# Expert blocks of a mixture-of-experts layer: ScalarE and VectorE take the block two ahead before the next block's gelus

### What is the reference?

```python
xt = padded_tokens.reshape(E, cap, H)
fc1 = jax.nn.gelu(jnp.einsum('ech,ehf->ecf', xt, moe_w1))
fc2 = jnp.einsum('ecf,efh->ech', fc1, moe_w2).reshape(T, H)
weighted = fc2 * padded_probs[:, None]
moe_out = jnp.zeros((N, H), hidden_states.dtype).at[padded_tid].add(weighted)
```

### Which lines change?

ScalarE now makes all four features of block m+2 and its half of w1h, and then the eight gelus of block m+1. VectorE makes xl of block m+2, then its w1h and w1l, and then the four hl of block m+1. The instructions themselves, their count, TensorE's order and the loads are as before.

```diff
@@ ScalarE
             for m in range(1, NBLK):
-                feature = features(m + 2) if m + 2 < NBLK else iter(())
+                if m + 2 < NBLK:
+                    for _ in features(m + 2):
+                        pass
+                    w1_high_part(m + 2)
                 if m + 1 < NBLK:
                     for f in range(FC):
                         gelu(m + 1, f)
-                        next(feature, None)
-                        if f == 1 and m + 2 < NBLK:
-                            w1_high_part(m + 2)
                     w2_high_part(m + 1)
@@ VectorE
                 if m + 1 < NBLK:
                     settle_rows(m + 1)
                     next(plan, None)
-                    for f in range(FC - 1):
-                        h_rest(m + 1, f)
-                        next(plan, None)
                 if m + 2 < NBLK:
+                    x_rest(m + 2)
+                    next(plan, None)
                     for c in range(PIECES):
                         w1_rest(m + 2, c)
                     next(plan, None)
-                    x_rest(m + 2)
-                    next(plan, None)
                 if m + 1 < NBLK:
-                    h_rest(m + 1, FC - 1)
-                    next(plan, None)
+                    for f in range(FC):
+                        h_rest(m + 1, f)
+                        next(plan, None)
                     w2_rest(m + 1)
                     next(plan, None)
                 scale(m)
```

### What does the profiler show before the change?

How to read it: one execution, slowest core, us unless ns; L and a number is a source line. 1 busy time by engine, 2 the same in 40 slices (tenths; PEclk the granted TensorE clock), 3 DMA queues, 4 the chain that set the end, 5 groups by cost and what they waited for, 6 DMA issues and landing times. The chain is left out here.

```text
span 1159.3 us, 25041 instructions
## 1 busy us (share of the span) xinstructions
PE 1089.0 (94%) x8034; PEld 996.0 (86%) x8036; DVE 922.5 (80%) x2311; ACT 810.5 (70%) x1840; POOL 536.9 (46%) x504
## 2 busy tenths in 40 slices
PE   7899999999999899999999988899999999999995
PEld 4799999999999678878787777789989888888995
DVE  6667877877877589999999987987777777778673
ACT  2467776767776579888888886567667667766761
POOL 0021222212212233487878766688655444544546
PEclk9999999999999989999999999899999999999998
DMA  8533443533522213355445574689687667666764
GB/s 306 117 99 96 146 124 115 157 113 115 155 78 79 73 41 99 102 153 159 150 147 159 153 234 154 171 214 217 173 198 193 171 177 187 181 164 161 192 137 66
DMA packets 119019, 171.82 MB, mean 148 GB/s; under 512 B 14508, under 2 KB 90188, under 8 KB 118860
## 3 DMA queue, kind: packets, MB, share of 16 engines
q1 hardware_dynamic: 92300, 136.00, 37.9%
q0 software_dynamic: 26592, 34.24, 15.4%
HBM read 104.04 MB, written 67.97 MB: 148 GB/s over the span
## 5 line engine op out<-in xcount | busy, mean ns | idle before, releaser
L1465 POOL DMA_INDIRECT out_rows<-y,row x142 | 229.4, 1616 | 180.0 <-DVE y L2119 144.6
L2012 DVE TENSOR_TENSOR hl<-h,hh 128x512 fp32r<-128x512 f32 (+1 forms) x156 | 99.7, 642 | 86.8 <-ACT h L1680 84.6
L182 PE MATMUL gh<-w2h,hh 128*128 128x256 f32 x568 | 161.4, 284 | 2.6 <-issue 2.6
L183 PE MATMUL gh<-w2l,hh 128*128 128x256 f32 x568 | 161.5, 284 | 0.0
L184 PE MATMUL gh<-w2h,hl 128*128 128x256 f32 x568 | 161.4, 284 | 0.0
L1679 ACT ACTIVATE hh<-gw 128x512 fp32r<-128x512 f32 (+1 forms) x78 | 44.0, 564 | 130.9 <-issue 127.7
L1435 POOL DMA_INDIRECT slot_rows<-kept,slot x104 | 106.6, 1025 | 28.8 <-issue 28.8
L182 PEld LDWEIGHTS gh<-w2h,hh 128*128 128x128 f32 x568 | 109.6, 193 | 3.9 <-issue 2.7
L183 PEld LDWEIGHTS gh<-w2l,hh 128*128 128x128 f32 x568 | 109.6, 193 | 1.2
L184 PEld LDWEIGHTS gh<-w2h,hl 128*128 128x128 f32 x568 | 109.7, 193 | 0.0
L941 POOL TENSOR_TENSOR layer_low<-whole,layer_high 128x528 fp32r<-128x528 f32 x32 | 41.7, 1324 | 127.2 <-ACT layer_high L859 127.2
(11 more groups left out here) (392 smaller groups left out, 3896.0 us busy)
## 6 DMA issues: line engine op xcount, KB each, us to landing
w1e<-in_moe_w SPq DMA_DIRECT2D x39, 512.0 KB
w2e<-in_moe_w SPq DMA_DIRECT2D x39, 512.0 KB, 3.3
xr<-slot_rows SPq DMA_DIRECT2D x32, 532.0 KB, 5.6
xg<-x_rows SPq DMA_DIRECT2D x62, 260.0 KB, 2.9
x_rows<-x SPq DMA_DIRECT2D x32, 264.0 KB, 2.9
xT<-in_xT SPq DMA_DIRECT2D x32, 256.0 KB, 2.8
x<-in_x SPq DMA_DIRECT2D x32, 256.0 KB, 3.3
out_rows<-res SPq DMA_DIRECT2D x64, 128.0 KB, 2.4
```

The costliest lines, as they stand in the source:

```text
L182: nc.tensor.matmul(out, at_a(ah), at_b(bh), start=first, stop=False, skip_group_check=True)
L183: nc.tensor.matmul(out, at_a(ah), at_b(bl), start=False, stop=False, skip_group_check=True)
L1465: g.indirect_dma_start(out=out, out_offset=bass.IndirectOffsetOnAxis(ap=row[m % NR][:, t:t + 1], axis=0), in_=y[m % 2][:, t, :], in_offset ...
L2012: v.tensor_tensor(hl[m % 2][:, f, 0:n], h[:, f, 0:n], hh[m % 2][:, f, 0:n].bitcast(F32), ALU.subtract).then_inc(hl_did, 1)
```

### How fast was the old version?

| | before |
|---|---|
| median of three runs | 1160.66 us (1159.48 to 1166.03) |
| the profiled execution | 1161.09 us, span 1159.3 us |
| PE (TensorE matmul) busy | 1089.0 us, 94% |
| PEld (TensorE weight load) busy | 996.0 us, 86% |
| DVE (VectorE) busy | 922.5 us, 80% |
| ACT (ScalarE) busy | 810.5 us, 70% |
| POOL (GpSimd) busy | 536.9 us, 46% |
| mean granted TensorE clock | 0.981 |

### What was expected?

TensorE was taken to bound the expert blocks. Waits of 7.5 us, perhaps 0.15 us for each of 12, and 1 to 2 us from 735 to 870 us were summed to about 9.5 us: 1151.0 us, range 1145.5 to 1157.0.

### Did it help?

Faster: a run takes 0.87% less time than it did.

| | before | after |
|---|---|---|
| median of 20 runs | 1162.52 us | 1153.72 us |
| range of the runs | 1156.77 to 1168.53 us | 1144.89 to 1164.02 us |
| the profiled execution's span | 1159.3 us | 1151.4 us |

The ratio is 0.9913, with a 95% interval of 0.9893 to 0.9934: the kernel is 0.9% faster, some 10 us by the ratio and 8.8 us by the medians. One run of the changed kernel, the longest at 1164.02 us, counts as a slow one and is left out of the ratio.

The account below looks back on a forecast made before the run.

Parts of the forecast that it names:

- two kinds of idle time: TensorE's waits from 870 to 1065 us: 4.7 us before first layers and 2.8 us before turns, six times each.
- one step: Features, xl and w1l go early into each round, while ScalarE waits 2.25 us before the first gelu; both waits go.
- 7.5 us of listed waits: TensorE's waits before first layers and turns, 870 to 1065 us, where short blocks are mixed in; all 7.5 us should go.
- 0.15 us for each of these 12 waits: Perhaps 0.15 us more gained per TensorE wait from 870 to 1065 us, as the pipeline fills again.
- 1 to 2 us of TensorE's idle time: Part counted as gain from TensorE's 4.2 us idle at 735 to 870 us; the first blocks' loads keep some.
- The feared price: Gelus and hl come later by some 2.5 us in each round; expected to stay hidden, with over 2 us left.
- The strongest case against: Later gelus keep banks; TensorE waits 0.5 us before some 35 first layers, costing 17 us: about 1170 us. Slower by over 0.5%: 0.05.
- 11.5 us for such a block: TensorE's time per long block, 368 matmuls being 4.6 blocks, against 7.9 us of ScalarE and 8.9 us of VectorE.

### Why was the prediction right?

**What bounds each round.** The prediction said that TensorE bounds the long blocks, where nothing is to be won, and that the gain is two kinds of idle time of TensorE among the short blocks: one for xl, the rest of the features of the block two ahead, and one for the last feature, before the turns of the next block. That held. It did not say which rounds those are, a round being the time from the start of one first layer to the start of the next. The main cause of the measured 0.9% is the seven rounds in which the second layer is that of a short block. TensorE then has 8.7 us of work between two first layers (9.05 us where the turns are of a long block), but before the change the chain of ScalarE and VectorE ended in xl only 10.15 to 10.36 us after the first layer began, and the rounds took 10.25 to 10.46 us. After it, the rounds are 8.69 to 9.05 us: 11.4 us less in all. With the new order in those seven rounds alone, the kernel took 1152.06 us, and with it in all other rounds alone 1163.96 us; the kernel before took 1164.88 us beside these two. Between the first layers of blocks 13 and 38, where the granted clock was 1.00 in all four traces, it is 271.28 us before, 259.82 with the whole change, 259.82 with the new order in the seven rounds and 270.38 with it in all others.

**The chain.** The timeline of the kernel before, in the last such round:

```profile
1048.11 0.47 PE L182 MATMUL gw<-xh,w1h 128*128 128x512 f32 x1
...
1049.82 0.60 ACT L1679 ACTIVATE hh<-gw 128x512 fp32r<-128x512 f32 x1 [3.50 <-issue]
...
1056.16 0.86 ACT L1665 ACTIVATE xTe<-gs,ln 128x512 f32<-128x512 f32 x1
...
1057.17 0.85 PE L190 MATMUL gs<-identr,xr 128*128 128x128 f32 x8 [0.48 <-ACT xTe L1665]
1057.23 1.22 DVE L2001 TENSOR_TENSOR xl<-xTe,xh 128x1024 fp32r<-128x1024 f32 x1
...
1058.55 0.47 PE L182 MATMUL gw<-xh,w1h 128*128 128x512 f32 x1 [0.53 <-issue]
```

The first gelu can start only when the first bank of the first layer is full, 1.71 us into the round. From there ScalarE goes through thirteen instructions, gelus with features between them, to the last feature, which ends at 1057.02. The turns follow 0.15 us later, xl ends at 1058.45, and the next first layer starts 0.10 us after that. "issue" before that matmul hides the releaser; the end of xl shows it. In a long round the chain fits inside the 11.9 us that TensorE needs (xl ended 10.2 to 10.3 us into the rounds from block 32 on), so it cost nothing there: those rounds are 11.9 us before and after.

**Why the new order takes it away.** The inputs of the features are ready almost when the round begins, since the turns come before the first layer (after the change the first feature started 0.20 us into the round); the inputs of the gelus are not. ScalarE idled 3.50 us here until the first gelu could begin. After the change the features run in that time, and xl is done 4.3 us into the round.

**Both engines are needed, which the prediction did not say.** It treated the early features and the early xl as one step. With ScalarE's new order alone the kernel took 1161.30 us, a ratio of 0.9977 whose interval (0.9933 to 1.002) holds 1: the turns no longer waited, but xl still stood behind the gelus' rests and the weights' rests on VectorE, and the seven rounds were 10.05 us: some 2.3 of the 11.4 us. With VectorE's new order alone it took 1193.99 us, 2.6% more than before: VectorE stood 3.23 us at xl, whose last feature was not there yet, with the rest of a finished gelu behind it. An engine that goes through its instructions in order must have them in the order in which their inputs come. Whether VectorE must move both xl and the weights' rests was not tested one by one.

The Trainium skill, "TensorE: Matmul & The Clock Gate", section "Architectural detail: the array is 16× 32×32, not 1× 128×128", says that the queues of ScalarE and VectorE are strictly first in, first out. By that, the 3.23 us in front of xl with ready work behind it are what one expects, and the trace agrees.

**The size of the gain.** The prediction took about 9.5 us, of 7.5 us of listed waits from 870 to 1065 us, 0.15 us for each of these 12 waits for the pipeline to fill again, and 1 to 2 us of TensorE's idle time from 735 to 870 us. These terms add up to 10.3 to 11.3 us, so its sum was added up too low. The measured ratio makes the gain 7.7 to 12.4 us, and its 1151.0 us lies 2.7 us from the median of 1153.72. The terms were better than the sum. That 1151.0 came so near is in part chance: it was counted from 1160.66 us, the time before in three runs, where 20 runs gave 1162.52. Six of the seven rounds lie in the stretch from 870 to 1065 us of the kernel before, and they gave 9.8 us where it had 9.3. The listed waits of all seven come to 8.8 us, and the rounds became 11.4 us shorter, so the price of a restart was 0.19 us for each of the 14 waits and not 0.15. In the last round, the idle times before the turns and before the matmul are 0.48 and 0.53 us, while the round is 1.39 us shorter after. The remaining 0.38 us lie in instructions that no longer overlap: without a wait the first matmul starts 0.62 us after the turns (1050.23 to 1050.85 after the change), within their listed 0.79 us, and with one it starts after they have ended.

The Trainium skill, "Perfetto Trace Analysis", section "Identifying the Most-Contended Engine", says that the busy share of matmuls is not a good measure of how close TensorE is to its roofline, because pipelined matmuls look smaller in the trace. No run here measures that distance. What the traces show is that listed idle time is no full measure of a gain either: 7.5 us of it stood where 9.8 us were won.

The 1 to 2 us came as well, though the prediction did not say from where. The first of the seven rounds, from block 13 to 14, lies in the stretch from 735 to 870 us. Before the change it held these two waits, and it became 1.55 us shorter:

```profile
867.24 0.50 PE L190 MATMUL gs<-identr,xr 128*128 128x128 f32 x4 [0.48 <-ACT xTe L1665]
868.45 0.47 PE L182 MATMUL gw<-xh,w1h 128*128 128x512 f32 x1 [0.71 <-issue]
```

The rounds ahead of it show no gain that is the order's. From the first layer of block 2 to that of block 13 the kernel before took 141.42 us and the changed one 140.60. With the old order in these rounds but the new one later it was 140.25, and with the new order here but the old one later 143.91, with a wait of 3.8 us for one block's rows. These differences go both ways with the loads, and no part of them can be put down to the order.

**The feared price did not come.** The strongest case against was that gelus that start later would hold their banks and make TensorE wait 0.5 us in each of some 35 rounds. The rounds of long blocks are 11.91 to 11.93 us from block 14 to block 37, and TensorE is busy for 53.00 of 53.00 us among them. (The prediction had 11.5 us for such a block, from a count of matmuls in one stretch; it takes 11.9.) Only the first gelus are later, by 1.7 us where the prediction had 2.5: in the rounds of long blocks from block 33 on, as in the last round with a short second layer, the first of them began 3.4 us into the round instead of 1.7, but the last ended 7.4 us into it instead of 8.2, since no features stand between them any more. So the last bank is free earlier than before. In that last short round w2h, ScalarE's last work, began at 1049.00, before the round's end at 1050.85.

**Where more slack went.** VectorE reaches y earlier, and GpSimd's wait for it fell from 132.3 to 70.5 us from 735 to 1130 us, while a wait of 40.0 us for earlier adds to land took part of its place. Neither is on the path: the rounds are TensorE's.

### What carries over to other kernels?

Find the shortest round of the bounding engine and compare it with the longest chain of the other engines through that round; the mean share of busy time hid that seven of 38 rounds were bound by a chain and the others by TensorE. In an in-order queue, put first what has its inputs when the round begins, and move producer and consumer together: ScalarE's half of this reordering alone gave 0.2%, which is not clear of noise, and VectorE's half alone cost 2.6%. Compare traces by the distance between fixed events in a stretch with the same granted clock: that of two long blocks repeated to 0.07 us here, where whole times spread by 1 to 2%.

### What was not expected?

The part of the program that the change does not touch varies by 7.9 us, nearly as much as the change moves: the first layer of block 1 starts at 700.97, 706.09, 705.83, 708.82, 701.60 and 701.17 us in the six profiled executions (before, the whole change, the new order in the seven rounds, in all others, ScalarE's part alone, VectorE's part alone). Of the 12.85 us by which the changed kernel is shorter from block 1 to block 38, its span shows only 7.9 us, because its execution had come to block 1 5.1 us later. What varies there goes with the granted clock: up to 700 us it was 0.99 in the three executions that came to block 1 first and 0.98 in the three others. The runs show the same: of the 20 of the changed kernel, two with a mean granted clock of 0.974 took 1161.21 and 1164.02 us, five with 0.981 took 1153.18 to 1153.98 us, and four with 0.987 to 0.990 took 1144.89 to 1146.35 us. Why the clock differs between executions stays open.
